# Making and sending the sort's exchange 16 columns at a time, and an output layer computed by features, in a fused vision-transformer kernel's first expert stage

**Profiler page.** How to read it: one execution, slowest core, us unless ns; L and a number is a source line. 1 busy time by engine, 2 the same in 40 slices (tenths; PEclk the granted TensorE clock), 3 DMA queues, 4 the chain that set the end, 5 groups by cost and what they waited for, 6 DMA issues and landing times. The chain is left out here.

```text
span 1282.6 us, 11127 instructions
## 1 busy us (share of the span) xinstructions
PE 527.4 (41%) x3598; PEld 407.9 (32%) x3598; DVE 717.2 (56%) x2723; ACT 128.9 (10%) x243; POOL 203.1 (16%) x213
## 2 busy tenths in 40 slices
PE   6945446272265555656898634110032820000000
PEld 6635444272131332334777632110022720000000
DVE  5999995786755445355775822000000169995077
ACT  2200000230111101103001102000010300000011
POOL 0000000000000000001000007777672000000712
PEclk9977778586567878877676556555555655555555
DMA  6000000000000000000000011111110000002101
GB/s 128 2 1 2 1 1 15 21 4 2 1 0 1 1 1 0 1 1 18 1 1 1 1 29 12 10 10 10 9 10 4 1 1 0 0 0 99 10 2 33
DMA packets 30501, 14.13 MB, mean 11 GB/s; under 512 B 25290, under 2 KB 30026, under 8 KB 30034
## 3 DMA queue, kind: packets, MB, share of 16 engines
q1 hardware_dynamic: 21376, 9.89, 2.9%
q0 software_dynamic: 6144, 2.37, 2.4%
q10 hardware_dynamic: 2904, 0.98, 0.5%
HBM read 8.51 MB, written 4.72 MB: 10 GB/s over the span
## 5 line engine op out<-in xcount | busy, mean ns | idle before, releaser
L1810 POOL DMA_INDIRECT gathered<-node_table,list_src_i x160 | 152.1, 951 | 53.8 <-issue 53.8
L1856 DVE TENSOR_TENSOR expert_out<-bank,e_b 128x512 f32<-128x512 f32 x16 | 11.0, 691 | 242.3 <-remote 178.6
L434 PE MATMUL bank<-dst_one_hot 128*128 128x128 bf16 x1024 | 74.2, 247 | 67.2 <-DVE dst_one_hot L497 67.2
L434 PEld LDWEIGHTS bank<-dst_one_hot 128*128 128x128 bf16 x1024 | 72.8, 114 | 68.8 <-DVE dst_one_hot L497 68.8
L1143 PE MATMUL bank<-place_one_hot_times_key,bin_one_hot 128*128 128x384 bf16 x160 | 54.3, 520 | 89.3 <-DVE place_one_hot_times_key L1235 89.3
L1844 PE MATMUL bank<-e_w,segment_rows 128*128 128x64 f32 x256 | 47.1, 362 | 89.7 <-DVE expert_out L1856 45.1
L1266 DVE SCALAR_TENSOR_TENSOR e_h2w<-bank,e_low,e_gate_rows 128x512 f32<-128x512 f32 x32 | 22.6, 746 | 102.1 <-PE bank L1134 102.1
L1831 PE MATMUL bank<-h_features,e_w 64*128 64x512 f32 x64 | 29.8, 963 | 113.9 <-issue 89.2
L1844 PEld LDWEIGHTS bank<-e_w,segment_rows 128*128 128x128 f32 x256 | 46.1, 277 | 94.4 <-DVE expert_out L1856 46.0
L497 DVE TENSOR_SCALAR dst_one_hot<-dst_hi 128x256 bf16<-128x256 bf16 x512 | 75.3, 351 | 1.1 <-ACT edge_keys_then_tokens L379 1.0
L497 DVE TENSOR_SCALAR dst_one_hot<-dst_lo 128x256 bf16<-128x256 bf16 x512 | 74.1, 346 | 0.0
(11 more groups left out here) (399 smaller groups left out, 1107.5 us busy)
## 6 DMA issues: line engine op xcount, KB each, us to landing
segment_table<-segment_rows SPq DMA_DIRECT2D x1, 3072.0 KB, 8.7
gathered<-node_table,list_src_i POOLq DMA_INDIRECT x160
dst_one_hot<-in_L_ffn_edge_index SPq DMA_DIRECT2D x2, 1024.0 KB, 7.3
out_dram<-edge_keys_then_tokens SPq DMA_DIRECT2D x4, 256.0 KB, 3.6
images<-in_x SPq DMA_DIRECT2D x2, 441.0 KB
images<-in_x ACTq DMA_DIRECT2D x2, 441.0 KB
e_w<-in_L_ffn_W SPq DMA_DIRECT2D x6, 128.0 KB
node_rows<-segment_table,segment_end_i POOLq DMA_INDIRECT x32
```

The source lines that it names most:

```text
L434: ins = pe.matmul(G.bank[0][:, 0:P], hot[u][:, b, 0:64, i:i + PAIR], hot[u][:, b, 64:P, i:i + PAIR], start=False, stop=True, skip_group_ch ...
L1810: pool.indirect_dma_start(Gt[:, j, :], None, A["table"], bass.IndirectOffsetOnAxis(ap=G.src_i[:, j:j + 1], axis=0)).then_inc(gat, 16)
```

**Starting point.**

| what | value |
|---|---|
| median of 3 runs | 1277.05 us (1271.48 to 1284.15) |
| the profiled execution | 1284.38 us, its span 1282.6 us |
| mean granted TensorE clock | 0.647 of full speed |
| DVE busy | 717.2 us (56%) |
| PE busy, PEld busy | 527.4 us (41%), 407.9 us (32%) |
| ACT busy, POOL busy | 128.9 us (10%), 203.1 us (16%) |

**Computes.**

```python
def _L0_ffn_ref(x, Wr, br, W1, b1, g1, be1, m1, v1, W2, b2, g2, be2, m2, v2, Wo, bo):
    feat = jnp.mean(x, axis=0)
    w = jax.nn.softmax(feat @ Wr + br, axis=-1)
    h = jnp.einsum('bfd,edh->bfeh', x, W1) + b1
    h = jax.nn.relu(_bn(h, g1, be1, m1, v1))
    h = jnp.einsum('bfeh,ehk->bfek', h, W2) + b2
    h = jax.nn.relu(_bn(h, g2, be2, m2, v2))
    y = jnp.einsum('bfeh,ehd->bfed', h, Wo) + bo
    return jnp.einsum('bfed,fe->bfd', y, w)
```

```python
e = jax.nn.leaky_relu(a_src[src] + a_dst[dst], negative_slope=0.2)
e_max = jax.ops.segment_max(e, dst, num_segments=M)
agg = jax.ops.segment_sum(msg, dst, num_segments=M)
```

**Patch.** The exchange and the output layer of `experts0` are written anew. The key is multiplied into the bin one-hot (the weights of the matmul, 128 wide) in place of the rank one-hot (the moving side, 192 wide). Each is made for 16 columns with one DVE instruction, in a form like that in which the bin one-hots of the stage before are made, from ranks and key halves that are stored as bf16 twice over. `send` has two matmuls of 192 columns for each key column in place of one of 384. A batch of 16 columns is made after each even step and sent in each odd step, one batch later. The output layer has `Wo` as weights and 512 tokens as columns, its result is copied by ACT to SBUF and transposed on PE, one step later.

```diff
-SEND = 8
-SEND_BUFS = 4
+SEND = 16
+SEND_BUFS = 2
...
-                    o.mark(dve.tensor_scalar(G.key_high[:, :], G.key_high[:, :], 1.0, None, ALU.add))
-                    o.mark(dve.tensor_scalar(G.key_low[:, :], G.key_low[:, :], -float(1 << KEY_LOW - 1), None, ALU.add))
+                    o.mark(dve.tensor_scalar(G.key_high[:, :, :], twice(hi_f), 1.0, None, ALU.add))
+                    o.mark(dve.tensor_scalar(G.key_low[:, :, :], twice(lo_f), -float(1 << KEY_LOW - 1), None, ALU.add))
...
+                    o.mark(dve.tensor_copy(G.rank[:, :, :], twice(rank)))
...
                 def send(q):
 
                     pe.wait_ge(made_s, q + 1)
+                    if q == 0:
+                        pe.matmul(sent, zero[:, :], G.hot[:, 0:3, :].rearrange("p t b -> p (t b)"), start=True, stop=False,
+                                  skip_group_check=True)
                     for i in range(SEND):
                         t = q * SEND + i
-                        ins = pe.matmul(sent, G.hot[:, t, :],
-                                        place[:, q % SEND_BUFS, i, :, :].rearrange("p k r -> p (k r)"),
-                                        start=(t == 0), stop=(t == SENT - 1), skip_group_check=True)
+                        for k in range(2):
+                            ins = pe.matmul(sent[:, k * SENT_RANKS:(k + 1) * SENT_RANKS], keyed[:, q % SEND_BUFS, k, i, :],
+                                            place[:, q % SEND_BUFS, i, :], start=False, stop=(t == SENT - 1),
+                                            skip_group_check=True)
                     ins.then_inc(sent_s, 1)
 
                 def out(g):
                     pe.wait_ge(gw_s, 2 * NPAIR * (g + 1))
                     if g >= 1:
                         pe.wait_ge(o_s, g)
-                    for c in range(GC):
-                        i, u = c // 2, c % 2
-                        for q in range(NPAIR):
-                            ins = pe.matmul(G.bank[6][:, c * D:(c + 1) * D], H2w[:, g % 2, u, q, i * P:(i + 1) * P],
-                                            w.Wo[:, u, q, :], start=(q == 0), stop=(q == NPAIR - 1))
+                    for q in range(NPAIR):
+                        for u in range(2):
+                            ins = pe.matmul(G.bank[6][rows_of(u), :], w.Wo[:, u, q, :], H2w[:, g % 2, u, q, :],
+                                            start=(q == 0), stop=(q == NPAIR - 1), skip_group_check=True)
+                    ins.then_inc(rt_mm, 1)
+
+                def to_tokens(g):
+                    pe.wait_ge(rt_s, g + 1)
+                    for i in range(CPT):
+                        ins = pe.transpose(G.bank[6][:, i * P:(i + 1) * P], RT[:, i * P:(i + 1) * P], G.ident[:, :])
                     ins.then_inc(o_mm, 1)
...
-                send(1)
                 pe.wait_ge(kept_s, 1)
                 for n in range(N + 1):
                     if 2 <= n < N:
                         layer1(n)
                     if n >= 1:
                         layer2(n - 1)
-                    send(n + 2)
                     if n >= 5 and n % NPAIR == 1:
                         out(n // NPAIR - 1)
-                send(N + 3)
+                    if n >= 5 and n % NPAIR == 2:
+                        to_tokens(n // NPAIR - 1)
+                    if n % 2:
+                        send(n // 2 + 1)
                 out(NG - 1)
+                send(SENT // SEND - 1)
+                to_tokens(NG - 1)
                 tf.tensor(pe, G)
...
+                def keep_out(g):
+                    act.wait_ge(rt_mm, g + 1)
+                    act.copy(RT[:, :], G.bank[6][:, :]).then_inc(rt_s, 1)
+
                 for n in range(1, N):
                     relu1(n)
+                    if n >= 5 and n % NPAIR == 1:
+                        keep_out(n // NPAIR - 1)
+                keep_out(NG - 1)
...
                 def make(q):
                     if q >= SEND_BUFS:
                         dve.wait_ge(sent_s, q - SEND_BUFS + 1)
-                    for i in range(SEND):
-                        t = q * SEND + i
-                        for k, key in enumerate((G.key_high, G.key_low)):
-                            ins = dve.tensor_scalar(place[:, q % SEND_BUFS, i, k, :], G.iota[:, :], G.rank[:, t:t + 1],
-                                                    key[:, t:t + 1], ALU.is_equal, ALU.mult)
+                    c, r = slice(q * SEND, (q + 1) * SEND), q % SEND_BUFS
+
+                    def twos(x, n):
+                        return x[:, c, :].unsqueeze(2).to_broadcast([P, SEND, n // 2, 2])
+
+                    dve.tensor_tensor(place[:, r, :, :].rearrange("p t (b i) -> p t b i", i=2),
+                                      G.iota[:, :].rearrange("p (b i) -> p b i", i=2).unsqueeze(1)
+                                      .to_broadcast([P, SEND, SENT_RANKS // 2, 2]), twos(G.rank, SENT_RANKS), ALU.is_equal)
+                    for k, key in enumerate((G.key_high, G.key_low)):
+                        ins = dve.tensor_tensor(keyed[:, r, k, :, :].rearrange("p t (b i) -> p t b i", i=2),
+                                                G.hot[:, c, :].rearrange("p t (b i) -> p t b i", i=2), twos(key, P),
+                                                ALU.mult)
                     ins.then_inc(made_s, 1)
...
-                make(2)
...
                     for u in range(2):
                         gated(n, u)
-                    make(n + 3)
+                    if n % 2 == 0:
+                        make(n // 2 + 2)
...
-                    if q == 1 and g >= 1:
+                    if q == 2 and g >= 1:
...
-                make(N + 3)
                 residual(dve, NG - 1)
```

More of the change, by code:

```diff
@@ L622, in attention0_and_sort @@
         pos = st.sb("place_in_run", [P, SORTED])
-        rank = G.rank
+        rank = st.sb("rank_f", [P, SORTED])
+        hi_f, lo_f = st.sb("key_high_f", [P, SORTED]), st.sb("key_low_f", [P, SORTED])
         rank_i = st.sb("rank_i", [P, SORTED], I32)
@@ L641, in attention0_and_sort, with twice @@
         cand, both = G.keys[:, 0:CAND], G.keys[:, :]
+        def twice(x):
+            return x[:, :].unsqueeze(2).to_broadcast([P, SORTED, 2])
         scat_last = st.sem("slots_written_0")
@@ L910, in _ @@
                                              ALU.bitwise_or))
-                    o.mark(dve.tensor_copy(G.key_high[:, :], hi_i[:, :]))
-                    o.mark(dve.tensor_copy(G.key_low[:, :], lo_i[:, :]))
+                    o.mark(dve.tensor_copy(hi_f[:, :], hi_i[:, :]))
+                    o.mark(dve.tensor_copy(lo_f[:, :], lo_i[:, :]))
                     o.mark(dve.tensor_scalar(pad_i[:, :], pad_i[:, :], BIN_BITS + 8, None, ALU.logical_shift_left))
                     o.then(dve.tensor_tensor_scan(pos[:, :], cont[:, :], cont[:, :], 0.0, ALU.mult, ALU.add))
-                    o.mark(dve.tensor_scalar(G.key_high[:, :], G.key_high[:, :], 1.0, None, ALU.add))
-                    o.mark(dve.tensor_scalar(G.key_low[:, :], G.key_low[:, :], -float(1 << KEY_LOW - 1), None, ALU.add))
+                    o.mark(dve.tensor_scalar(G.key_high[:, :, :], twice(hi_f), 1.0, None, ALU.add))
+                    o.mark(dve.tensor_scalar(G.key_low[:, :, :], twice(lo_f), -float(1 << KEY_LOW - 1), None, ALU.add))
                     o.then(dve.tensor_tensor(bin_i[:, :], bin_i[:, :], pad_i[:, :], ALU.bitwise_or))
@@ L1099, in experts0 @@
         N = NG * NPAIR
-        place = st.sb("place_one_hot_times_key", [P, SEND_BUFS, SEND, 2, SENT_RANKS], BF16)
+        place = st.sb("place_one_hot", [P, SEND_BUFS, SEND, SENT_RANKS], BF16)
+        keyed = st.sb("bin_one_hot_times_key", [P, SEND_BUFS, 2, SEND, P], BF16)
+        zero = st.sb("e0_zero_weights", [P, P], BF16)
+        RT = st.sb("e0_out_by_feature", [P, TILE])
+        rt_mm, rt_s = st.sem("e0_out_by_feature_mm"), st.sem("e0_out_by_feature_kept")
         bias_kept = st.sb("e0_bias", [P, D])
@@ L1107, in experts0 @@
         sent = G.bank[7][:, 0:2 * SENT_RANKS]
+        assert 2 * SENT_RANKS == 3 * P
         with nc.Block() as block:
@@ L1241, in _ @@
                 dve.tensor_copy(feat[:, 1, :], feat[:, 0, :]).then_inc(feat_s, 1)
+                dve.memset(zero[:, :], 0.0)
                 make(0)
@@ L2150, in program @@
             G.iota = early.sb("ranks_iota", [P, SENT_RANKS], BF16)
-            G.rank = early.sb("rank_f", [P, SORTED])
-            G.key_high, G.key_low = early.sb("key_high", [P, SORTED]), early.sb("key_low", [P, SORTED])
+            G.rank, G.key_high, G.key_low = (early.sb(n + "_twice", [P, SORTED, 2], BF16)
+                                             for n in ("rank", "key_high", "key_low"))
             G.hot = early.sb("bin_one_hot", [P, SORTED, P], BF16)
```

**After the run.** Run time went down by 9.7%.

The changed kernel takes 1154.58 us in the median of 10 runs (1149.47 to 1162.0), the kernel before 1280.0 us in 10 runs of the same chips. The ratio is 0.9026 with a 95% interval of 0.8993 to 0.9059, so about 125 us less.

The account below looks back on a forecast made before the run. A circle of waits, with no engine full, was taken to bound the stage's 200 us. Shorter loop and tail and 5 us in front gave 85 to 110 us less; 92 us was taken: 1185 us, range 1162 to 1222 us.

Parts of the forecast that it names:

- the size given to the loop: From first to last gated: eight pairs of steps with three output layers, put at 82 to 115 us.
- a circle of waits: Gated, make, send and two layers wait on each other in `experts0`, 10.7 us a step; the change takes make and send out.
- The making of 16 columns: On DVE, ranks 1.8 us and two keyed one-hots 2.5 us: 4.3 us in place of 2 x 3.9 us.
- The output layer: On PE, 4 overlapped pairs of 512 columns: 3.5 to 7 us; with transposes compared to 7.6 us before.
- its transposes: On PE, transposes of the output layer's result: 1.2 to 1.8 us.
- The send of 16 columns: On PE, twice the weight loads: 3.2 us at the higher clock, twice that at 1.2 GHz, against 2 x 2.74 us.
- a sum at 2.4 GHz and one at 1.2 GHz: PE's need for two steps of the loop: 7.6 us at the higher clock, some 12 us at the lower.
- 92 us off in all: Saving chosen for the whole kernel from 85 to 110 us, all on the path, giving 1185 us.
- eight pairs at 7.9 us: DVE's need for two steps: 2.8 us gated, 4.3 us make, about 0.8 us waiting for half a layer 2.
- best tail and front: Tail after the last gated falls from 18 to 9 to 15 us; 5 us go before the first gated.
- The way to the other side: TensorE stays at 1.2 GHz, weight loads unhidden, output pairs one after another, later stages less clock: some 1292 us; slower, chance 0.02.

**Why the prediction was right in direction and too high.**

The main cause is that PE's send no longer waits for a batch that is made in the same step. Before, PE's send in a step waited for 8 columns that DVE could make only behind the gated of the same step, and the next layers stood behind that send: 10.7 us a step. With each send moved one step later (the last two behind the last output layer) and no operation changed, a step took 5.8 us and the kernel 1180.91 us against 1273.93 us (ratio 0.9269, interval 0.9204 to 0.9334). That is 93 us, three quarters of the 125 us of the whole change. The counter-test agrees: the changed kernel with its lead taken away and all its new operations kept went from 1154.58 back up to 1189.80 us.

The shares do not add up, though. That last kernel, with the old coupling and the new operations, is still 84 us faster than the one before: it makes 16 columns in the 3.9 us that 8 took, and PE's wait comes once in two steps (14.2 us for two steps where it was 2 x 10.7 us). So the order is worth 93 us when it comes first and 35 to 39 us when it comes last, because the cheaper making in larger batches shortens the same circle.

The step that failed is the size given to the loop. It was put at 82 to 115 us and measured 75.8 us; the mechanism was right.

Point by point:

- That a circle of waits bounds the stage, and that the change takes the making and the send out of it, was right, as just shown.
- The making of 16 columns, estimated at 4.3 us from the bin one-hots of the stage before. Right: one batch went from 398.97 to 402.91 us, 3.9 us, where two batches of 8 took 7.8 us. The Trainium skill's page "VectorE: DVE Perf Modes", section "The perf-mode tier table (the rule you actually need)", gives 1224 ns for a bf16 `tensor_tensor` of 2048 elements; here it was 1218 ns, so the broadcast pair form keeps that rate. The old form took 32 instructions of 192 elements for 16 columns, one started every 0.24 us, the new one takes three of 2048 or 3072. That the number of instructions is what made the old form slow was not tested.
- The making's share of the gain had not been split off. With the new order and the new output layer but the old making, the kernel took 1170.87 us, 16 to 18 us more than with the whole change. It pays because DVE is what fills that kernel's loop (busy 82.9 of 89 us); in the whole change PE is the fuller one (64.8 of 74 us, DVE 54.1 us).
- The output layer was estimated at 3.5 to 7 us and its transposes at 1.2 to 1.8 us. It took 3.65 us three times of four, near the low end, and the transposes 0.60 to 0.66 us, under it.
- The send of 16 columns was estimated at some 3.2 us at the higher clock: 2.81 us.
- The loop, estimated at 82 to 115 us for eight pairs of steps with three output layers, is the term that was mis-sized: it measured 75.8 us. It had been laid between a sum at 2.4 GHz and one at 1.2 GHz, and 92 us off in all was taken near the middle. The measured loop ran at a granted clock of 0.98, so only the sum at the higher clock was real. The rows before the change could have told:

```profile
465.50 1.62 PE L1122 MATMUL bank<-h_features,e_w 64*128 64x512 f32 x4
...
483.59 1.13 PE L1122 MATMUL bank<-h_features,e_w 64*128 64x512 f32 x4
```

  Layer 1 took 1.62 us (2.02 us a step earlier) behind PE's wait of 5.3 us and the send that follows it, and 1.13 us right behind a busy output layer; in the middle of the new loop PE never waits more than 1.71 us. The clock belongs to the wait that is removed. What it was worth in the old circle was shown by putting 24 matmuls of zero weights into PE's wait: 1273.93 us fell to 1247.17 us, the step from 10.7 to 8.9 us. Its share of the 93 us was not separated.
- The sum was also added up wrongly. By the prediction's own terms at the higher clock, eight pairs at 7.9 us and three output layers with transposes at 3.5 + 1.2 us make 77.3 us and not 82; with it and the prediction's best tail and front (9 and 5 us), 119 us were to be had. With 82 us it is 181.9 - 82 in the loop, 18.4 - 9 behind it and 5 in front, 114 us, of which the prediction's sum kept 110, while its range reached down to the whole. Measured are 106.1 + 10.0 + 6.0, 122.2 us.
- That the sum at the higher clock came so near (20.5 us for four steps with an output layer, 19.8 us measured) is in part luck: two steps without an output layer took 8.4 to 8.8 us and not 7.9, in part since residual and bias additions on DVE (0.7 us each) were left out, and two with one took 11.0 us and not 12.6, since DVE made its batch while PE ran the output layer.
- The way to the other side that was feared, a TensorE that stays at 1.2 GHz, did not come about in the loop.
- Of the 127.8 us between the two profiled spans, 5.6 us lie behind the stage. The next stage, from the last residual to the first row gathered, has the same code and took 191.4 us before and 186.2 us after. In two profiles of one and the same kernel (the change with the old output layer) it took 174.6 and 184.7 us. So this difference is within the scatter of single executions, and the stage's 122 us account for nearly all of the medians' 125 us.

**What to carry to other kernels.**

When two in-order engines hand work to each other once a step, write down for each wait whether what it waits for could have been made a step earlier; here a lead of one batch, with the same instructions, brought 93 of the 125 us by itself. Cheaper work in larger batches shortens the same circle, so the two gains do not add up, and each is worth less behind the other. Price the step after such a change at the clock that the rows show for a busy TensorE, not at that of the rows in which it waited, and add the terms again before setting the bounds. Behind a right order cheaper work pays only where its engine fills the step (16 to 18 us here), so it is to be costed after the order.

**What the runs showed of the hardware.**

- Useless work made the kernel faster. With 24 zero-weight matmuls in each step the granted clock of the loop rose from 0.79 (from 424 to 567 us) to 0.99 (from 417 to 548 us), and the kernel got 27 us faster. The Trainium skill's page "TensorE: Matmul & The Clock Gate", section "What's actually happening", says that the throttled state is the default and activity releases it; this run agrees, and here the clock rose although the added matmuls multiplied by zeros.
- A busy PE does not always keep the clock. In the changed kernel with the old output layer put back (64 matmuls of 64 columns, each with its own 128 x 128 weights), PE was 0.9 busy from 389 us on, and the third output layer, one layer behind a wait of only 1.7 us, took 13.5 us at the lower clock where the first two had taken 7.4 us; a second profile showed 13.6 us at the same place. The send right behind still took 4.84 us, then layers 1 and 2 and the next send were back at the higher clock (1.13, 1.09 and 2.81 us), and the fourth output layer fell again (13.3 us at a granted clock of 0.50, PE and PEld both busy all the time). The table in that section of the Trainium skill's page gives 2.4 GHz to a busy engine; here the measurement decides. The cause stays open. The wait is not enough for it, since the second output layer stood behind the same 1.7 us and took 7.4 us. Neither is the shape of the matmuls: in the kernel before with each send one step later the last three output layers, of the same shape, took 7.3, 7.3 and 7.4 us in a loop in which PE waits in most steps. The new output layer, with 512 columns on each weight load, took 3.65 us three times of four, and 5.2 us in the last, behind a wait of 3.8 us.
- Because of that, the new output layer was worth 21 to 24 us in all, not the 10 us that its length at one clock gives.
